# Spectrum copies side by side with another load order in front, and the last chunk in halves with down products by chunk and rank behind the loop

## The chip, the core and the metric

The kernel runs on one core of a Trainium2 chip. Five engines work side by side and meet only at semaphores: TensorE (PE in the profile; its weight loads are listed apart as PEld), VectorE (DVE), ScalarE (ACT), GpSimd (POOL) and SyncE (SP), which here issues the transfers. The metric is the time of one execution in microseconds (us), the median of several runs.

## The reference, cut to what matters

The input is 4 images of 32 x 32 pixels with 64 channels; the spectral part takes image rows for channels, columns for latitudes and the 64 channels for longitudes.

```python
x = x + spherical_conv(ln(x), weights, pct, w)         # rfft, x pct*w, product per (l, m), x pct, irfft
t = tokens(x)
t = t + moe_ffn(ln(t), gate_w, gate_b, w1, w2, w3)     # 16 experts, silu(h1)*h2, best two weighted
x = image(t)
x = x + conv3x3(ln(x), magnitude_aware(w) * mask)      # scale = mean|w| per filter
t = tokens(x)
logits = mean(t', axis=1) @ Wr + br                    # t' = ln(t); one choice of 2 of 8 experts per image
u = w_dense @ (gelu(t' @ W1 + b1) @ W2 + b2) + t'
t = t + ln(u) * gamma + beta
```

`magnitude_aware` needs the mean of |w| over all taps and input channels, so the convolution's kernel waits for a reduction over the whole weight.

## The kernel before, in words

Each engine has one instruction stream, written out by hand, with counting semaphores. The 32 image rows are handled in four chunks of 8 (`PAIR` = 8 tiles of 128 tokens x 64 channels), numbered 0 to 3.

**Front.** Per chunk: input, a norm (`A0` to `A3`), turn, DFT on TensorE. Then 32 modes m of a forward Legendre product into `PA` (L535), 64 x 128 each. `PA` is copied into the operand `Lb` (in `regL`), at first zeroed, whose index order is (l, m, q, x): ScalarE makes eight copies of 32 x 512 values (L906), VectorE eight. The mode products (L575, the line names are those of the profile) are 2 halves `hi` of 32 modes m with 4 degrees each; a product loads 32 columns of `Lb` as weights and streams 64 columns of `Wm`. `Wm[0..3]` serve the first half, `Wm[4..7]` the second. SyncE loads them in this order: input, `pct_fwd`, `quad`, `pct_inv`, `Wm` 0 to 3, and, once the DFT is through, the two convolution weights `cvr` and `cvm`, then `Wm` 4 to 7. Between the halves TensorE sums `cvsum` over partitions (L564); VectorE's and GpSimd's `cvsc`, `conv_signs`, `conv_kernel` (L301, L309) build the convolution's kernel `cva` from it. `legendre_back` (L545) runs from the second half on, behind every eight modes. The front ends for TensorE when the five weight peaks `amax` (L319) are there and it turns them (L552).

**Loop.** 64 steps of the 16-expert network, from about 82 to 281 us, each with a gate row loaded and broadcast.

**Behind the loop.** Chunk 3 of the tokens leaves the loop, gets its norm `X3`, is split into two float16 parts, turned by TensorE and copied by ScalarE into three shifted copies (`LAST_SHIFTS`, L1007); `conv_last` multiplies them with the nine taps (L667). VectorE adds the convolution to the tokens and makes the norms `L2` and `L3` of chunks 2 and 3; `rmean` are the tokens' weights in the mean, from `L3`'s reciprocal alone; the mean goes into `routing`, which chooses two experts for each of four images (`taken`, `tws`). TensorE then computes `ffn_hidden(0..15)` (L824, L825, two matmuls each: the experts' first product for a quarter of the tokens), ScalarE the gelus (L1110), TensorE `ffn_down` (L838) and the residual (L830), and VectorE sums, scales and norms (`summed` L1561, `scaled` L1567, `normed` L1575, `finish` L1581; the power is GpSimd's, L1158) chunks Z0 to Z3, which are stored one after the other. `add_beta` (L1206) is GpSimd's.

`keep_clock(n)` issues n matmuls of 128 x 128 on the identity into a spare part of `PA`; `KEEP` names the places and counts.

## Time and profile before

| | |
|---|---|
| median of 3 runs | 347.44 us (347.32 to 347.49) |
| profiled execution, its own time | 346.52 us |
| its span in the profile | 344.4 us |
| PE busy | 289.8 us in 2751 matmuls |
| DVE busy | 257.3 us |
| POOL busy | 211.7 us |
| ACT busy | 190.4 us |

The profiled execution's own time is 2.1 us longer than its span. "Busy" counts an engine's instructions and not its waits, so a share of the span says how full an engine is, not whether it decides the time. The clock that the throttle granted to TensorE is a share of full speed (1.00 is 2.4 GHz, 0.50 is 1.2 GHz); the mean over the span is 0.958. The names in a row are output, inputs, sizes (partitions x elements) and number of instructions.

### The profile page before, as it was taken

The numbers are of one execution on the slowest core, as the hardware profiler recorded it, in microseconds if no ns is written. First come the engines' busy times: TensorE is split into PE (matmuls) and PEld (weight loads), VectorE is DVE, ScalarE is ACT, GpSimd is POOL, SyncE is SP. The second block draws the span as 40 slices with busy tenths as digits, with TensorE's granted clock in tenths as the row PEclk, the third lists the DMA queues.
The fourth block names the chain that finished last, engine by engine and source line by source line (L and its number), as shares of the span: only waits on it lengthen the run. The fifth ranks groups of instructions, "written<-read, shape, count | busy, mean of one in ns | idle before, by whom it ended". The sixth has DMA issues, their size and how long they took to land.

```text
span 344.4 us, 7320 instructions
## 1 busy us (share of the span) xinstructions
PE 289.8 (84%) x2751; PEld 148.6 (43%) x2751; DVE 257.3 (75%) x489; ACT 190.4 (55%) x286; POOL 211.7 (61%) x189
## 2 busy tenths in 40 slices
PE   4646588659999798998998998998999997989940
PEld 4546577525323232432542332453323365875540
DVE  7788256899899877989568889657997557776166
ACT  6798236944565355554635554735455743468551
...
GB/s 188 421 417 400 156 144 74 1 4 299 371 219 33 251 246 184 183 125 8 279 245 149 171 126 11 225 272 135 113 182 61 2 0 3 2 0 3 4 5 122
DMA packets 14539, 50.21 MB, mean 146 GB/s; under 512 B 2472, under 2 KB 3240, under 8 KB 13096
## 3 DMA queue, kind: packets, MB, share of 16 engines
...
q8 instruction: 22, 0.36, 0.4%
...
## 4 chain that ended last, share of the span: by engine, by line
PE 45%; DVE 12%; ACT 4%; issue 3%; POOL 1%; DVEq 0%; ACTq 0%; POOLq 0%
PE PC L709 13%; PE PA L690 7%; PE PA L691 5%; PE PA L699 4%; PE PA L700 4%; PE PC L656 3%; DVE regU L1471 2%; PE PC L699 2%; PE PC L700 2%; PE PC L838 1%; ACT Wm L1049 1%; DVE regT L1575 1%; PE PC L614 1%; DVE stats L1266 1%; DVE res L1415 1%
## 5 line engine op out<-in xcount | busy, mean ns | idle before, releaser
L1194 POOL TENSOR_TENSOR regL<-regU,Wm 128x512 f32<-128x512 f32 x114 | 150.8, 1352 | 51.1 <-DMA Wm<-gate_rows 22.2
L1049 ACT ACTIVATE Wm<-PA,inv 128x512 f32<-128x512 f32 x128 | 87.0, 687 | 87.9 <-PE PA L691 84.1
L1471 DVE SCALAR_TENSOR_TENSOR regU<-PA,inv,Wm 128x512 f32<-128x512 f32 x86 | 63.0, 744 | 26.1 <-ACT Wm L1049 23.2
L709 PE MATMUL PC<-regL,w 128*64 128x512 f32 x256 | 68.6, 616 | 2.8 <-ACT regL L999 1.8
L690 PE MATMUL PA<-regL,w1s 128*128 128x512 f16 x128 | 49.3, 385 | 2.3 <-ACT Wm L1049 2.3
L691 PE MATMUL PA<-regL,w1s 128*128 128x512 f16 x128 | 48.8, 381 | 0.0
L1471 DVE SCALAR_TENSOR_TENSOR regU<-PC,inv,Wm 128x512 f32<-128x512 f32 x42 | 31.2, 744 | 12.1 <-ACT Wm L1049 11.2
L690 PEld LDWEIGHTS PA<-regL,w1s 128*128 128x128 f16 x128 | 12.6, 99 | 56.5 <-ACT Wm L1049 47.4
L699 PE MATMUL PA<-regL,w2s 128*128 128x512 f16 x86 | 32.9, 382 | 2.5 <-DVE regU L1471 2.1
L700 PE MATMUL PA<-regL,w2s 128*128 128x512 f16 x86 | 32.8, 382 | 0.0
L709 PEld LDWEIGHTS PC<-regL,w 128*64 128x64 f32 x256 | 12.9, 134 | 30.0 <-issue 23.8
L1158 POOL TENSOR_TENSOR stats<-stats,mhalf 128x8 f32<-128x8 f32 x10 | 16.9, 1686 | 0.8
L699 PE MATMUL PC<-regL,w2s 128*128 128x512 f16 x42 | 15.9, 379 | 0.3 <-DVE regU L1471 0.2
L700 PE MATMUL PC<-regL,w2s 128*128 128x512 f16 x42 | 15.9, 379 | 0.0
L691 PEld LDWEIGHTS PA<-regL,w1s 128*128 128x128 f16 x128 | 12.6, 98 | 5.2
L699 PEld LDWEIGHTS PA<-regL,w2s 128*128 128x128 f16 x86 | 8.4, 98 | 14.3 <-DVE regU L1471 4.0
L1483 DVE TENSOR_TENSOR regL<-regU,Wm 128x512 f32<-128x512 f32 x12 | 13.8, 1152 | 0.4
L1157 POOL TENSOR_SCALAR stats<-stats 128x8 f32<-128x8 f32 x10 | 3.0, 296 | 17.3 <-DVE stats L1273 17.0
L656 PEld LDWEIGHTS PC<-cvs,regG 128*128 128x128 f16 x207 | 11.9, 98 | 3.1 <-issue 2.4
L656 PE MATMUL PC<-cvs,regG 128*128 128x128 f16 x207 | 12.5, 219 | 0.6 <-DVE res L1415 0.6
L700 PEld LDWEIGHTS PA<-regL,w2s 128*128 128x128 f16 x86 | 8.5, 98 | 9.6 <-issue 0.2
L521 PE MATMUL PA<-early_sb 128*128 128x128 f32 x88 | 12.2, 295 | 0.0
...
## 6 DMA issues: line engine op xcount, KB each, us to landing
...
```

Of the source, the lines that this page charges most:

```text
L521: mm(PA[:, 3 * CH:3 * CH + P], eye[:, :], eye[:, :], start=True, stop=True)
L656: last = mm(M1[:, i * P:(i + 1) * P], XC[dw][:, t0 + i + dh, :], cvs[:, tap].rearrange("p a c -> p (a c)"), start=(tap == 0), stop=(tap == ...
L690: mm(h1p[u % 2], w1s[:, 0, ws], x, start=True, stop=False)
L691: mm(h1p[u % 2], w1s[:, 1, ws], x, start=False, stop=True).then_inc(h1_ready, 1)
L699: mm(h2p[u % 3], w2s[:, 0, ws], x, start=True, stop=False)
L700: mm(h2p[u % 3], w2s[:, 1, ws], x, start=False, stop=True).then_inc(h2_ready, 1)
L709: last = mm(yp[C * half:C * half + C, :], w3[:, e, :], hid[(2 * it + half) % HSL], start=(e == 0), stop=(e == E0 - 1))
L1049: acti(ssb[u % 4], h1p[u % 2], ACT.Silu, scale=inv[:, S_W1:S_W1 + 1]).then_inc(silu_ok, 1)
L1158: nc.gpsimd.tensor_tensor(rstd[i], var[i], mhalf[:, :], ALU.pow).then_inc(ln_rs, 1)
L1194: nc.gpsimd.tensor_tensor(hid[u % HSL], tsb[u % 4], gbc[it % RING][:, half * CH:(half + 1) * CH], ALU.mult).then_inc(hid_ok, 1)
L1471: v.scalar_tensor_tensor(out=tsb[u % 4], in0=h2p[u % 3], scalar=inv[:, S_W2:S_W2 + 1], in1=ssb[u % 4], op0=ALU.mult, op1=ALU.mult).then_in ...
L1483: v.tensor_tensor(hid[u % HSL], tsb[u % 4], gbc[it % RING][:, half * CH:(half + 1) * CH], ALU.mult).then_inc(hid_dve, 1)
```

## The change

In front, `Lb` is laid out as (m, q, x, l), so that the eight degrees l of one spectrum copy are neighbours. The copies are made for groups of 8 modes instead of 16 (16 of 32 x 256 on each engine), and the Legendre products run in two halves of that order, each signalled by itself. The mode products' weights, 32 columns, lie 8 floats apart in this layout. SyncE's order changes: `quad` ahead of input chunks 1 to 3, `pct_inv` behind `Wm` 0 to 3, `Wm` 4 to 7 ahead of the convolution's weights. Six `keep_clock` matmuls stand between the halves of the mode products, and the sum over `cvsum` stands behind mode 15 of the second half, where it stood between the halves. The inverse table is copied after the spectra.

Behind the loop the last chunk X3 is scaled, split, turned and shifted in two halves (`half_out`, `half_low`, and `turn_last` and `shifted_last` with one bank each), and the norms `L2` and `L3` are made in parts as tokens come (`ln_a_part`, `sq_part`). The token weights are made from each norm as soon as its reciprocal is there (`token_weights`, `rmean[0]` and `rmean[1]`), and GpSimd's `add_beta` and low half of chunk 2 stand behind them. The choice's products are shared out: GpSimd does images 0 and 1 of both ranks, VectorE 2 and 3. The copy of the third expert product moves from ScalarE to VectorE. The down products go one chunk c and rank k at a time, eight groups of 32. The last chunk Z3 is normed and stored in two halves, and chunk 2 is finished by GpSimd.

```diff
-KEEP = {"DFT": 8, "L1": 12, "X3": 6, "conv": 4, "L2": 8, "choice": 6}
+KEEP = {"DFT": 8, "modes": 6, "L1": 16, "X3": 2, "L2": 6, "choice": 2}
...
-        Lb = regL[:, :].rearrange("p (l m q x) -> p l m q x", l=LP, m=NM, q=LQ)
+        Lb = regL[:, :].rearrange("p (m q x l) -> p m q x l", l=LP, m=NM, q=LQ)
...
-        cgroups = [(0, 4), (4, 3), (7, 4), (11, 4), (15, 4), (19, 4), (23, 1), (24, 4), (28, 4)]
+        cgroups = [(0, 4), (4, 3), (7, 4), (11, 4), (15, 4), (19, 4), (23, 4), (27, 3), (30, 2)]
...
+        def spectrum_of(g, r, q):
+
+            p0, f0 = C * (g % 2) + 32 * r, 2 * CH * (g // 2)
+            return PA[p0:p0 + 32, f0:f0 + 2 * CH].rearrange("p (m b l) -> p m b l", m=8, b=B)[:, :, :, q * LP:(q + 1) * LP]
+
+        def spread_to(g, r, q):
+
+            return Lb[32 * q:32 * q + 32, 8 * g:8 * g + 8, q, r * B:(r + 1) * B, :]
...
+            def vector_rows(b, k):
+                v.tensor_scalar(f2x[:, b, k, :], f2[:, bass.ds(taken[b, k], 1), :].rearrange("p a c -> p (a c)"),
+                                tws[:, 2 * b + k:2 * b + k + 1], None, ALU.mult).then_inc(sel_ok1, 1)
...
+            v.tensor_copy(tws[:, 0:2 * B], RT[:, 24:24 + 2 * B]).then_inc(rt_ok, 1)
             v.tensor_copy(wdT[:, :], RT[0:E1, P:2 * P]).then_inc(rt_ok, 1)
-            v.tensor_copy(tws[:, 0:2 * B], RT[:, 24:24 + 2 * B]).then_inc(rt_ok, 1)
-            dve.wait_ge(rt_ok, 5)
-            for b in range(B):
-                v.tensor_scalar(f2x[:, b, 1, :], f2[:, bass.ds(taken[b], 1), :].rearrange("p a c -> p (a c)"),
-                                tws[:, 2 * b + 1:2 * b + 2], None, ALU.mult).then_inc(sel_ok1, 1)
+            dve.wait_ge(rt_ok, 4)
+            vector_rows(2, 0)
+            vector_rows(3, 0)
+            dve.wait_ge(xL_ps, 1)
+            v.tensor_copy(XT3[:, 3 * PAIR:, :].rearrange("p h k -> p (h k)"), ML).then_inc(xL_ok, 1)
             dve.wait_ge(rt_ps, 6)
             v.tensor_copy(bia[:, :], RT[:, 2 * P:2 * P + C]).then_inc(rt_ok, 1)
+            vector_rows(2, 1)
+            vector_rows(3, 1)
             dve.wait_ge(rt_ok, 6)
-            for k in (2, 3, 0, 1):
+            for k in (0, 1, 3, 2):
                 tokens = xh3[:, k * PAIR:(k + 1) * PAIR, :]
                 v.tensor_tensor(tokens, tokens, bia[:, :].unsqueeze(1).to_broadcast([P, PAIR, C]), ALU.add).then_inc(bias_ok, 1)
...
+            sp.dma_start(quad[:, :], t["quad"]).then_inc(leg_in, 16)
             for k in range(1, NT // PAIR):
                 load_input(k)
             sp.dma_start(pfw, t["pct_fwd"]).then_inc(leg_in, 16)
-            sp.dma_start(quad[:, :], t["quad"]).then_inc(leg_in, 16)
-            sp.dma_start(piv, t["pct_inv"]).then_inc(piv_in, 16)
 
             def modes(lp):
                 sp.dma_start(Wm[lp][:, :], t["modes"][lp]).then_inc(wm_in[lp], 16)
 
             for lp in range(4):
+                modes(lp)
+            sp.dma_start(piv, t["pct_inv"]).then_inc(piv_in, 16)
+            for lp in range(4, LP):
                 modes(lp)
             sp.wait_ge(xf_ps, 4)
             sp.dma_start(cvr, t["conv_w"]).then_inc(conv_in, 16)
             sp.dma_start(cvm, t["conv_m"]).then_inc(conv_in, 16)
-            for lp in range(4, LP):
-                modes(lp)
...
-            for i in range(4):
-                sp.wait_ge((fin_pool, fin_dve)[i // 2], i % 2 + 1)
+            for i in range(3):
+                sp.wait_ge(fin_pool, i + 1)
                 sp.dma_start(out[:, i * PAIR:(i + 1) * PAIR, :], res[:, i * PAIR:(i + 1) * PAIR, :]).then_inc(out_done, 16)
-            sp.wait_ge(out_done, 64)
+            for i in range(2):
+                part = slice(3 * PAIR + 4 * i, 3 * PAIR + 4 * i + 4)
+                sp.wait_ge(fin_dve, i + 1)
+                sp.dma_start(out[:, part, :], res[:, part, :]).then_inc(out_done, 16)
+            sp.wait_ge(out_done, 80)
...
-                    m = mh * (NM // 2) + i
+                    m = i // 8 * 16 + mh * 8 + i % 8
                     last = mm(PA[C * mh:C * mh + C, i * P:(i + 1) * P],
                               XF[:, 2 * m:2 * m + 2, :].rearrange("p r c -> p (r c)"),
                               PB[:, m, :, :].rearrange("p b l -> p (b l)"), start=True, stop=True)
-            last.then_inc(spec_ps, 1)
+                if i % 8 == 7:
+                    last.then_inc(spec_ps, 1)
...
+                    keep_clock(KEEP["modes"])
...
-                    if hi == 0 and m % 16 == 0:
-                        pe.wait_ge(spec_a, m // 16 + 1)
-                        pe.wait_ge(spec_d, m // 16 + 1)
+                    if hi == 0 and m % 8 == 0:
+                        pe.wait_ge(spec_a, m // 8 + 1)
+                        pe.wait_ge(spec_d, m // 8 + 1)
                     for lo in range(GL):
                         lp = hi * GL + lo
                         last = mm(px[32 * lo:32 * lo + 32, m * C:(m + 1) * C],
-                                  Lb[:, lp, m].rearrange("p q x -> p (q x)"), Wm[lp][:, m * C:(m + 1) * C],
+                                  Lb[:, m, :, :, lp].rearrange("p q x -> p (q x)"), Wm[lp][:, m * C:(m + 1) * C],
...
+                    if hi == 1 and m == 15:
+                        pe.wait_ge(ones_ok, 1)
+                        pe.wait_ge(cv_abs, 1)
+                        mm(PA[:, 3 * CH:3 * CH + C], ones[:, :], cvsum[:, :], start=True, stop=True).then_inc(cv_ps, 1)
...
-            pe.wait_ge(ln_xh, ln_use["L2"] + 1)
-            token_sum(2)
-            pe.wait_ge(rmean_ok, 1)
-            for j in range(PAIR):
-                last = mm(RT[0:C, 0:B], xc[ln_set["L3"]][:, j, :], rmean[:, j, :], start=False, stop=(j == PAIR - 1))
+            for i, u in enumerate(("L2", "L3")):
+                pe.wait_ge(rmean_ok, i + 1)
+                for j in range(PAIR):
+                    last = mm(RT[0:C, 0:B], xc[ln_set[u]][:, j, :], rmean[i][:, j, :], start=False,
+                              stop=(i == 1 and j == PAIR - 1))
             last.then_inc(rt_ps, 1)
             pe.wait_ge(rt_ok, 1)
             mm(RT[0:B, 8:16], meanT[:, :], wr[:, :], start=True, stop=True).then_inc(rt_ps, 1)
-            turn("L2")
             pe.wait_ge(rt_ok, 2)
             mm(RT[0:B, 16:24], ones[0:B, 0:B], rt[:, 2, :], start=True, stop=True).then_inc(rt_ps, 1)
+            turn("L2")
...
-            for n in range(4):
+                                  start=(c < 3 and k == 0 and j == 0), stop=(k == 1 and j == PAIR - 1))
+                if k == 1:
+                    last.then_inc(fy_ps, 1)
+
+            for n in range(6):
                 ffn_hidden(n)
             pe.wait_ge(rt_ok, 3)
             mm(RT[:, 24:24 + 2 * B], ones[0:B, :], rt[:, 10, :], start=True, stop=True).then_inc(rt_ps, 1)
             mm(RT[0:E1, P:2 * P], rt[:, 9, :], spread[:, :], start=True, stop=True).then_inc(rt_ps, 1)
-            ffn_hidden(4)
-            ffn_hidden(5)
+            ffn_hidden(6)
             pe.wait_ge(rt_ok, 5)
             mm(RT[:, 2 * P:2 * P + C], wdT[:, :], f2b[:, :], start=True, stop=True).then_inc(rt_ps, 1)
-            ffn_hidden(6)
             ffn_hidden(7)
-            pe.wait_ge(m0_free, m0_use["L2"] + 1)
             pe.wait_ge(ysb_ok, NP_)
             ffn_down(0, 0)
+            pe.wait_ge(m0_free, m0_use["L2"] + 1)
             pe.wait_ge(xL_ok, 1)
-            for n in range(8, 12):
-                ffn_hidden(n)
+            ffn_hidden(8)
+            ffn_hidden(9)
+            ffn_down(1, 0)
+            ffn_hidden(10)
+            ffn_hidden(11)
             ffn_down(0, 1)
-            ffn_residual(2)
+            ffn_hidden(12)
+            ffn_hidden(13)
+            ffn_down(1, 1)
+            ffn_hidden(14)
+            ffn_hidden(15)
+            ffn_down(2, 0)
             pe.wait_ge(rt_ok, 6)
-            ffn_residual(3)
-            for n in range(12, 16):
-                ffn_hidden(n)
-            ffn_down(1, 0)
-            ffn_down(1, 1)
+            ffn_residual()
+            ffn_down(2, 1)
+            ffn_down(3, 0)
+            ffn_down(3, 1)
...
+            for n in range(4):
                 gelu(n)
-                if n in (13, 15):
-                    sq_z((n - 13) // 2)
+            xt3_out(2)
+            for n in range(4, 16):
+                gelu(n)
+                if n in (11, 13):
+                    sq_z((n - 11) // 2)
             load_root()
...
+            pool.wait_ge(rmean_ok, 2)
             add_beta(0)
+            split_low_(2)
             add_beta(1)
...
+            def token_weights(i, u):
+
+                r = rstd[ln_set[u]]
+                dve.wait_ge(ln_rs, ln_use[u] + 1)
+                step(v.reciprocal(r, r))
+                v.tensor_tensor(rmean[i], wide(r, B), tab[:, C_MEAN:C_MEAN + B].unsqueeze(1).to_broadcast([P, PAIR, B]),
+                                ALU.mult).then_inc(rmean_ok, 1)
+
+            ln_a_part("L2", 0, 7, l2_xc)
             centre_down()
             add_conv(6)
-            ln_a("L2", tiles(2))
+            ln_a_part("L2", 7, 8, ln_xc)
+            ln_a_part("L3", 0, 3, l3_xc)
+            ln_b("L2")
             add_conv(7)
-            ln_b("L2")
+            ln_a_part("L3", 3, 6, l3_xc)
             add_conv(8)
-            ln_a("L3", tiles(3))
-            ln_c("L2", hk(2))
+            ln_a_part("L3", 6, 8, ln_xc)
+            token_weights(0, "L2")
             ln_b("L3")
-            i3 = ln_set["L3"]
-            dve.wait_ge(ln_rs, ln_use["L3"] + 1)
-            step(v.reciprocal(rstd[i3], rstd[i3]))
-            v.tensor_tensor(rmean, wide(rstd[i3], B), tab[:, C_MEAN:C_MEAN + B].unsqueeze(1).to_broadcast([P, PAIR, B]),
-                            ALU.mult).then_inc(rmean_ok, 1)
-            v.tensor_tensor(hk(3), xc[i3], wide(rstd[i3]), ALU.mult).then_inc(ln_xh, 1)
+            token_weights(1, "L3")
+            for u, k in (("L2", 2), ("L3", 3)):
+                i = ln_set[u]
+                v.tensor_tensor(hk(k), xc[i], wide(rstd[i]), ALU.mult).then_inc(ln_xh, 1)
             routing(dve, step)
...
+            def last_half(part):
+
+                i = ln_set["Z3"]
+                s = slice(3 * PAIR + 4 * part, 3 * PAIR + 4 * part + 4)
+                v.tensor_tensor(zf[:, s, :], zf[:, s, :], wide(rstd[i][:, rows_of(part)]), ALU.mult).then_inc(z3_half, 1)
+                dve.wait_ge(z3_half, part + 1)
+                v.tensor_tensor(res[:, s, :], res[:, s, :], zf[:, s, :], ALU.add).then_inc(fin_dve, 1)
 
             summed(0)
             ln_b("Z0")
+            summed(1)
             scaled(0)
-            summed(1)
             ln_b("Z1")
             step(scaled(1))
             normed(0)
+            summed(2)
             normed(1)
             ln_b("Z2")
             step(scaled(2))
+            ln_b("Z3")
             normed(2)
-            ln_b("Z3")
             step(scaled(3))
-            finish(2)
-            normed(3)
-            finish(3)
+            dve.wait_ge(beta_ok, 4)
+            dve.wait_ge(ln_rs, ln_use["Z3"] + 1)
+            step(v.reciprocal(rstd[ln_set["Z3"]], rstd[ln_set["Z3"]]))
+            last_half(0)
+            last_half(1)
```

On TensorE, the middle of the front, from the Legendre products to the second half of the modes. Before (L535 Legendre, L575 mode products, L564 the sum over `cvsum`, L545 the inverse Legendre):

```order
L535 MATMUL PA<-regU,regF 64x128 x32
L575 MATMUL PC<-Wm,regL 32x64 x128
L564 MATMUL PA<-cvsum,ones 128x64
L575 MATMUL PA<-Wm,regL 32x64 x64
L545 MATMUL PC<-regG,regU 64x128 x16
L575 MATMUL PA<-Wm,regL 32x64 x32
L545 MATMUL PC<-regG,regU 64x128 x16
```

After, with L549, L588, L600 and L560 as the same four, and L535 now `keep_clock`:

```order
L549 MATMUL PA<-regU,regF 64x128 x32
L588 MATMUL PC<-Wm,regL 32x64 x128
L535 MATMUL PA<-early_sb 128x128 x6
L588 MATMUL PA<-Wm,regL 32x64 x64
L560 MATMUL PC<-regG,regU 64x128 x16
L600 MATMUL PA<-cvsum,ones 128x64
L588 MATMUL PA<-Wm,regL 32x64 x32
L560 MATMUL PC<-regG,regU 64x128 x16
```

The sum over `cvsum` has moved behind 64 mode products and 16 inverse Legendre products of the second half, and six `keep_clock` matmuls are new at its old place.

On TensorE at the end of the routed network, before (L824, L825 hidden, L838 down, L830 residual):

```order
L825 MATMUL PA<-regL,Wm 128x512
L838 MATMUL PC<-regG,regU 32x64 x64
L830 MATMUL PC<-regF,early_sb 128x512 x2
L824 MATMUL PA<-regL,Wm 128x512
L825 MATMUL PA<-regL,Wm 128x512
...
L838 MATMUL PC<-regG,Wm 32x64 x128
```

After (L860, L861 hidden, L877 down, L866 residual):

```order
L877 MATMUL PC<-regG,regU 32x64 x32
L860 MATMUL PA<-regL,Wm 128x512
L861 MATMUL PA<-regL,Wm 128x512
...
L877 MATMUL PC<-regG,Wm 32x64 x32
L866 MATMUL PC<-regF,early_sb 128x512
L877 MATMUL PC<-regG,Wm 32x64 x96
```

The down products stood in groups of 64 for one rank of two chunks, the last two behind all hidden products; now a group of 32 stands between pairs of hidden products, and 32, a residual product and 96 at the end. In the profile each of these products, as each mode product, is two instructions.

On VectorE at the end, before (L1567 scaled, L1574 reciprocal, L1575 normed, L1581 finish, L1273 the sum of squares):

```order
L1575 TENSOR_TENSOR regT<-regT,stats 128x512 x2
L1273 TENSOR_REDUCE stats<-sq 128x8
L1567 TENSOR_TENSOR regT<-PC,gam 128x512
L1574 RECIPROCAL stats<-stats 128x8
L1575 TENSOR_TENSOR regT<-regT,stats 128x512
L1273 TENSOR_REDUCE stats<-Wm 128x8
L1567 TENSOR_TENSOR regT<-PC,gam 128x512
L1581 TENSOR_TENSOR res<-res,regT 128x512
L1574 RECIPROCAL stats<-stats 128x8
L1575 TENSOR_TENSOR regT<-regT,stats 128x512
L1581 TENSOR_TENSOR res<-res,regT 128x512
```

After (L1691 scaled, L1698 and L1725 reciprocals, L1699 normed, L1705 and L1707 a half of Z3, normed and added, L1352 the sum of squares):

```order
L1699 TENSOR_TENSOR regT<-regT,stats 128x512
L1352 TENSOR_REDUCE stats<-sq 128x8
L1691 TENSOR_TENSOR regT<-regT,gam 128x512
L1352 TENSOR_REDUCE stats<-Wm 128x8
L1698 RECIPROCAL stats<-stats 128x8
L1699 TENSOR_TENSOR regT<-regT,stats 128x512
L1691 TENSOR_TENSOR regT<-PC,gam 128x512
L1725 RECIPROCAL stats<-stats 128x8
L1705 TENSOR_TENSOR regT<-regT,stats 128x256
L1707 TENSOR_TENSOR res<-res,regT 128x256
L1705 TENSOR_TENSOR regT<-regT,stats 128x256
L1707 TENSOR_TENSOR res<-res,regT 128x256
```

The last two passes of 512 elements per chunk have become two pairs of 256 for Z3, and the norm of Z2 now stands between the two reductions and their reciprocals, with no add of chunk 2 on this engine.

## Rows read from the trace of the kernel before

**Rows 1.** Timeline, engines beside TensorE in front: start us, us, engine, line, operation, idle.

```profile
21.51 8.47 ACT L906 ACTIVATE regL<-PA 32x512 f32<-32x512 f32 x8 [0.43 <-PE PA L535]
...
24.84 1.66 POOL L301 TENSOR_SCALAR regT<-regT 128x576 f32<-128x576 f32 x1 [8.14 <-DMA regT<-in_conv_m]
...
30.00 1.22 DVE L1339 TENSOR_REDUCE cvsum<-regT 128x64 f32<-128x576 f32 x1
...
34.82 2.14 POOL L309 TENSOR_SCALAR regT<-regT 128x576 f32<-128x576 f32 x1 [5.09 <-DVE cvsc L1349]
...
51.19 0.74 DVE L319 TENSOR_REDUCE amax<-regT 128x1 f32<-128x576 f32 x1
...
53.38 3.41 DVE L319 TENSOR_REDUCE amax<-Wm 128x1 f32<-128x2048 f32 x2 [1.45 <-DMA Wm<-in_w]
```

**Rows 2.** Stretches: busy us (count) by engine, TensorE clock, DMA share, GB/s.

```profile
28.00:30.00 2.00, 1.04 (x57) 0.88 (x48) 1.96 (x2) 1.97 (x2) 1.65 (x2) 0.90 1.01 422
...
39.00:40.00 1.00, 0.00 (x0) 0.00 (x0) 0.00 (x0) 0.00 (x0) 0.92 (x2) 0.50 0.00 0
```

**Rows 3.** Timeline, TensorE in front; in brackets the idle time before.

```profile
30.12 1.50 PE L575 MATMUL PC<-Wm,regL 128*32 128x64 f32 x90 [1.08 <-ACT regL L906]
...
34.92 2.33 PE L575 MATMUL PA<-Wm,regL 128*32 128x64 f32 x87 [0.53 <-DMA Wm<-in_modes]
...
40.65 1.38 PE L575 MATMUL PA<-Wm,regL 128*32 128x64 f32 x41 [3.40 <-issue]
41.96 3.66 PE L545 MATMUL PC<-regG,regU 128*64 128x128 f32 x32
...
46.58 1.97 PE L545 MATMUL PC<-regG,regU 128*64 128x128 f32 x32
...
57.26 0.27 PE L552 MATMUL PC<-early_sb,amax 128*5 128x128 f32 x1
```

**Rows 4.** Timeline, from the last turned chunk to the chosen experts.

```profile
293.92 2.80 ACT L1007 ACTIVATE regG<-PC 128x1024 f16<-128x1024 f16 x3 [0.79 <-PE PC L614]
...
295.00 4.80 PE L667 MATMUL PA<-cvs,regG 128*128 128x128 f16 x81 [0.17 <-ACT regG L1007]
...
305.32 0.19 DVE L1549 TENSOR_TENSOR lg<-stats,early_sb 128x32 f32<-128x32 f32 x1
...
305.60 1.53 POOL L1206 TENSOR_TENSOR xs<-regF,xs 128x512 f16<-128x512 f32 x1 [9.40 <-DVE lg L1549]
...
309.64 0.15 DVE L376 FIND_INDEX8 ridx<-rt 4x8 uint32<-4x8 f32 x1
```

**Rows 5.** Timeline, the second expert stage.

```profile
309.42 2.65 PE L521 MATMUL PA<-early_sb 128*128 128x128 f32 x12
...
312.60 1.45 ACT L1110 ACTIVATE regU<-PA,f1bx,inv 128x512 f32<-128x512 f32 x2 [0.70 <-PE PA L825]
...
317.85 1.99 PE L838 MATMUL PC<-regG,regU 128*32 128x64 f32 x128
...
323.53 1.98 PE L830 MATMUL PC<-regF,early_sb 128*128 128x512 f32 x4
...
331.57 0.91 PE L838 MATMUL PC<-regG,Wm 128*32 128x64 f32 x49 [0.83 <-issue]
```

**Rows 6.** Timeline, the end.

```profile
331.98 2.09 POOL L1158 TENSOR_TENSOR stats<-stats,mhalf 128x8 f32<-128x8 f32 x1
...
334.10 1.74 DVE L1575 TENSOR_TENSOR regT<-regT,stats 128x512 f32<-128x512 f32 x1 [1.53 <-POOL stats L1158]
...
340.79 0.69 DVE L1581 TENSOR_TENSOR res<-res,regT 128x512 f32<-128x512 f32 x1
```

**Rows 7.** The page's list of DMA queues: packets, MB, share of 16 engines.

```profile
q8 instruction: 22, 0.36, 0.4%
```

**Rows 8.** One line's instructions (count, ns min/median/max).

```profile
L1280 DVE TENSOR_TENSOR xh<-Wm,stats x5: 692/1181/1749, 86.9 to 290.9; 128x512 f32<-128x512 f32 x5
```

**Rows 9.** Stretches, ahead of the second expert stage; columns as in rows 2.

```profile
309.50:311.50 2.00, 2.00 (x12) 2.00 (x11) 0.85 (x7) 1.87 (x4) 0.26 (x2) 0.50 0.00 0
```

280 lines of the change are left out of this document (171 added, 109 removed).

## Prediction

> **What bounds the kernel now.** I read the table of stretches first, for the DMA share and the granted clock, then the timeline of the front (to 82 us) and of everything behind the expert loop (from 276 us), and last the page's chain. The loop between them, 82 to 281 us, keeps its instructions and its order; nothing there is forecast to move, so the change is worth what the front and the tail are worth.
>
> In front, the reader should see TensorE wait for data and then limp. The spectrum copies on ScalarE (and eight like them on VectorE) run from 21.51 to 29.98 us at 1.06 us each [rows 1]. The first half of the mode products could not end before that, but the second half was held by something else: it began at 34.92, when the last mode weights had landed, with the DMA engines full all the while at 422 GB/s [rows 2, 3]. After 87 of the 128 instructions ahead of the first inverse Legendre block (a product is two in the trace) it stopped for 3.40 us with no releaser named and no wait in the code at that place; in that hole the DMA engines were idle for at least a microsecond and the granted clock stood at 0.50, that is 1.2 GHz [rows 2, 3]. It came back slow: 41 instructions in 1.38 us, 33.6 ns each, against 16.7 ns for the 90 at 30.12, and the first inverse Legendre block took 3.66 us against 1.97 for the next [rows 3]. The front ends for TensorE at 57.26, where it turns the weights' peaks [rows 3], and VectorE's last peak, ready at 56.79 [rows 1], is there by chance at the same time.
>
> In the tail no engine is full; it is a chain of handovers. The points to remember: convolution products 295.00 to 299.80, token weights at 305.51, experts chosen at 309.79 [rows 4], first gelu 312.60, first down products 317.85, last down products at 332.48 [rows 5], GpSimd's second power at 334.07, last VectorE operation at 341.48 [rows 6].
>
> **The front, term by term.** *Load order.* The two convolution weights (128x576 floats each, 0.59 MB together) go from ahead of the mode weights 4 to 7 to behind them. At 422 GB/s [rows 2] that is 1.4 us: the second half starts at 33.5 instead of 34.92. The other reorderings (the inverse Legendre table behind modes 0 to 3, the small quadrature load earlier) shift what is not waited for. The copies themselves, now 16 of half the size per engine and 8 floats long in a row on both sides, gain nothing by themselves: even at half of 1.06 us each they run from about 19.6 (half of the Legendre products is now enough to start them) to 28.1, and cover is there until 33.5. If the loads landed earlier than I think, this cover would be what is paid.
>
> *The hole.* Instructions come to TensorE in packets of 16 KB (0.36 MB in 22) [rows 7]. My reading is that the next packet was late behind the weight traffic. In the new program six keep-clock matmuls and a wait of about 5 us lie between the two halves, so the packet wanted at 77 instructions into the second half has some 8 us to arrive instead of 7. I take 0.7 us of the 3.40 as left; bounds 0 and 3.40. Gain 2.7.
>
> *Clock.* The wait before the second half stays long enough that I expect 1.2 GHz at its start: 128 instructions at 33.6 ns are 4.3 us, where 2.33 and 1.38 were spent (loss 0.6); the first Legendre block is then halfway between 3.66 and 1.97 (gain 0.85) [rows 3]; the moved sum product costs 0.2. Together 0.05 gained, taken as 0.
>
> *Weight loads.* This term speaks against the change. With l innermost, the 32 columns that a mode product loads lie 32 bytes apart; before, they were neighbours. No strided weight load is in this trace. The nearest row is VectorE reading the same convolution weights at a step: 1.22 us, against 0.74 for as many elements in a row [rows 1], a factor of 1.65. Applied to 16.7 ns it gives 28 ns, which is below the 33.6 of the slow clock, so only the 128 instructions behind pay: 1.4 us. Bounds: nothing, or twofold in both parts, 2.2 + 4.3 = 6.5. I take 1.4. The first half pays too, but it ends some 5 us before its cover does.
>
> The Trainium skill (Advanced Engine Details and Errata, SBUF Cachelines) says that accesses which each touch a new 16-byte line are slower than those that hit the same line again. By that rule, read as a halved rate, the sum would be 5.1 us worse than mine at most. The strided VectorE row agrees in direction, at 1.65 instead of 2.
>
> *GpSimd's chain.* The convolution weights now land when the modes did, 34.9. Three sign steps of at most 1.66 us [rows 1] end at 39.9; the sum that the kernel steps wait for is ready at about 40.4 (it waits for the fifth combination, 37.2, and a reduction of 1.22); five steps of at most 2.14 + 4 x 1.66 end by 49.2; peaks of 0.74 and 3.41 [rows 1] by 53.4. TensorE's own path gives 57.26 - 1.4 - 2.7 + 1.4 = 54.6, so this chain is hidden, but it caps the gain at 3.9.
>
> Front: **-2.7 us**, between -3.9 and +2.4.
>
> **The tail, term by term.** *Last chunk in halves.* Three shifted copies of 0.93 us stood before 295 [rows 4]; with halves the first is 0.5 us long and starts 0.7 earlier, so the 81 products run 293.2 to 298.0. VectorE then never waits: from 292.5 it has ten and a quarter passes of 512 elements at 0.69 [rows 6] and about 25 instructions with 0.15 of fixed share each [rows 4], 10.8 us, so both token weights are ready at 303.3 instead of 305.51: -2.2.
>
> *To the choice.* GpSimd now adds beta and takes its low half between 303.3 and 308, where VectorE makes the normed tokens of two chunks instead of one. VectorE operations with both inputs in SBUF and GpSimd's exclude one another here: the same operation takes 692 ns or up to 1749 [rows 8], and GpSimd's took 1.53 at 305.60 [rows 4]. One collision costs up to 1.26; between none and three I take one: the choice is 1.0 earlier (308.8).
>
> *To the first gelu.* Twelve keep-clock instructions at 0.22 us held TensorE until 312.07 although the choice fell at 309.79 [rows 4, 5]; four remain. First gelu about 311.4: -1.2.
>
> *Down products by chunk and rank.* ScalarE no longer copies a 1024-element block between the second and the third gelu (VectorE does, ahead of its bias sums). Down products of one chunk and rank are 64 instructions, 1.0 us, half of 1.99 [rows 5]; the first can start at 315.2 when the fourth gelu and the first rows of both engines are in. From there TensorE has eight of them, eight hidden pairs, one residual product instead of two (1.98 for two [rows 5]) and few waits: chunk 1 is summed at 321.9, chunk 3 at 328.0, where 332.48 was.
>
> *The end.* Before, the two last chunks came out together at 332.48 and VectorE waited for the second power at 334.07, then worked 7.4 us without a pause [rows 6]. Now the second power hangs on chunk 1: from 321.9, a sum, a square, a reduction, a GpSimd step and a power of up to 2.09 [rows 6], with a scaling before it, end at 327.2. Behind it VectorE has one product that meets GpSimd's finish (1.74 as at 334.10), two reductions, two scalings of which one meets GpSimd again (1.3), one product, two reciprocals and four half operations: 8.5 us, 335.7 against 341.48. The last store is half as large; I count nothing for it.
>
> Tail: **-5.8 us**, between -4.5 and -7.7.
>
> Sum -8.5 us. The profiled execution took 346.52, 0.92 below the median of the runs, 347.44; so 338.0 on its scale, **338.9** on that of the median.
>
> **Rivals.** *The mode products stay slow:* the hole is only moved (+2.7), or the weight loads double (+0.8 at the fast clock alone, +5.1 in all). For it speaks the strided row, against it the slow clock, which hides part. About 341.7. *Everything fits:* no cost for strided loads, no late packet, GpSimd always in VectorE's gaps. Front -3.9 by the cap, tail -7.7: 335.8. *The clock stays low (slower):* the keep-clock matmuls before the experts go from 8 + 6 to 6 + 2, and four before the convolution go. From 309.5 to 311.5 the granted clock was 0.50, 1.2 GHz, behind the small products of the routing, with TensorE busy on the keep-clock matmuls throughout [rows 9]. If it then stays at 1.2 GHz through the experts, the eight down pieces and the residual, 9.0 us at 2.4 GHz, take 18, and the gain of 8.5 is gone; it decides only if nearly all of that work runs slow. Against it: here it was fast again by the first down products, 64 of whose instructions took 1.0 us. 348. *Nothing of it is on the path,* so no change: only if both stages were hidden behind the loop, and the loop waits for the front's last peak.
>
> **How the numbers follow.** Forecast 0.48 (337.0 to 340.6 on its own), slow mode products 0.25, everything fits 0.19, clock low 0.06, no change 0.02. A range from 335.2 to 342.6 leaves out the clock case and the ends of the two next to the forecast. 0.2% (0.7 us) is about what tells a change from none here; faster 0.92, same 0.02, slower 0.06.
>
> **What would show it.** In the profile after: the second half of the mode products starting near 33.5 and a hole of under 1 us in it; weight loads of the modes longer than before, or not; the peak turned near 54.6; token weights 2 us earlier, relative to the loop's end, and a VectorE operation of over 1.2 us beside GpSimd's beta; four gelus before any copy; the last down product some 4.5 us earlier than the tail's shift alone, and VectorE's last stretch still full. I would be wrong if the hole is no late packet and comes back, if strided weight loads cost threefold, or if the tail's VectorE operations meet GpSimd's at every turn (each 1.26).

## The result, and the profile after

The changed kernel takes 341.99 us (341.39 to 343.92, 4 runs) where the kernel before takes 347.38 (346.43 to 347.49): a ratio of 0.9875, 95% interval 0.983 to 0.992. It is faster, by 4.3 us (ratio) to 5.4 us (medians): half to two thirds of the 8.5 us that were forecast. The profiled execution took 342.10 us.

The page of the kernel after, its head:

```profile
span 340.3 us, 7342 instructions
...
PE 290.9 (85%) x2741; PEld 147.6 (43%) x2741; DVE 262.6 (77%) x513; ACT 188.2 (55%) x300; POOL 211.8 (62%) x186
```

The timeline of the kernel after, in front (start, duration, engine, line; the bracket is the idle time ahead and what ended it). L588 are the mode products, L535 the keep-clock products, L560 the inverse Legendre products, L567 the turned peaks, L330 VectorE's 5 x 5 product with the peaks, L572 its spreading on TensorE, L1254 and L1257 GpSimd's zeroing of the convolution's border, L1269 its first product with a gate row, L660 the last turn of the expert loop:

```profile
27.31 0.64 PE L588 MATMUL PC<-Wm,regL 128*32 128x64 f32 x25 [0.52 <-DVE regL L1376]
31.82 1.30 PE L588 MATMUL PC<-Wm,regL 128*32 128x64 f32 x39 [3.87 <-issue]
33.05 2.93 PE L535 MATMUL PA<-early_sb 128*128 128x128 f32 x12
35.91 2.44 PE L588 MATMUL PA<-Wm,regL 128*32 128x64 f32 x128
39.17 1.97 PE L560 MATMUL PC<-regG,regU 128*64 128x128 f32 x32 [0.82 <-DVE regU L1416]
...
53.74 0.93 POOL L1254 MEMSET regG<- 128x128 f16 x6 [3.69 <-PE PA L605]
54.21 0.27 PE L567 MATMUL PC<-early_sb,amax 128*5 128x128 f32 x1 [0.54 <-DVE amax L322]
54.73 1.28 POOL L1257 MEMSET regG<- 128x136 f16 x2
54.84 1.18 DVE L330 TENSOR_SCALAR q<-early_sb,q 5x5 f32<-5x5 f32 x1
56.08 0.38 PE L572 MATMUL PC<-q,ones 5*128 5x5 f32 x2 [1.59 <-DVE q L330]
57.74 2.07 PE L766 MATMUL PA<-late_sb,Wm 128*128 128x128 f32 x8
...
81.31 2.50 POOL L1269 TENSOR_TENSOR regL<-regU,Wm 128x512 f32<-128x512 f32 x2 [25.31 <-DMA Wm<-gate_rows]
...
285.45 0.66 PE L660 MATMUL PC<-early_sb,regL 128*128 128x128 f32 x4 [0.70 <-ACT regL L1044]
```

The rows of the kernel before that answer to the lower half (L1182 is GpSimd's zeroing, L327 VectorE's 5 x 5 product, L331 an operation behind its spreading, L729 the turned blocks of L766, L1194 the gated product, L643 the last turn):

```profile
57.88 0.26 DVE L327 TENSOR_SCALAR q<-early_sb,q 5x5 f32<-5x5 f32 x1
58.19 0.38 PE L557 MATMUL PC<-q,ones 5*128 5x5 f32 x2 [0.66 <-DVE q L327]
58.49 1.30 POOL L1182 MEMSET regG<- 128x136 f16 x2
58.81 1.01 DVE L331 TENSOR_SCALAR amaxr<-amaxr 128x5 uint32<-128x5 uint32 x1
60.05 1.16 PE L729 MATMUL PA<-late_sb,Wm 128*128 128x128 f32 x8 [0.25 <-ACT Wm L1015]
...
82.00 2.50 POOL L1194 TENSOR_TENSOR regL<-regU,Wm 128x512 f32<-128x512 f32 x2 [22.20 <-DMA Wm<-gate_rows]
...
285.90 0.66 PE L643 MATMUL PC<-early_sb,regL 128*128 128x128 f32 x4 [0.70 <-ACT regL L999]
```

The timeline of the kernel after, behind the loop. L1288 is GpSimd's beta, L1675 VectorE's normed tokens of chunk 3, L362 a 4 x 8 product of the routing, L379 the choice, L860 hidden products, L388 rows of the third expert product on VectorE, L877 down products, L1233 GpSimd's second power, L1699 the product that waits for it:

```profile
303.06 1.58 POOL L1288 TENSOR_TENSOR res<-res,bet 128x512 f32<-128x512 f32 x1 [16.41 <-DVE lg L1657]
303.44 1.75 DVE L1675 TENSOR_TENSOR regF<-Wm,stats 128x512 f32<-128x512 f32 x1
306.17 1.71 POOL L1288 TENSOR_TENSOR res<-res,bet 128x512 f32<-128x512 f32 x1
306.86 1.04 DVE L362 TENSOR_SCALAR rt<-rt,rc 4x8 f32<-4x8 f32 x1
309.14 0.15 DVE L379 FIND_INDEX8 ridx<-rt 4x8 uint32<-4x8 f32 x1
310.73 0.63 PE L860 MATMUL PA<-regL,Wm 128*128 128x512 f16 x1
316.43 0.46 DVE L388 TENSOR_SCALAR regG<-regL,tws 128x64 f32 x2
317.79 1.10 PE L877 MATMUL PC<-regG,regU 128*32 128x64 f32 x64
323.80 1.10 PE L877 MATMUL PC<-regG,regU 128*32 128x64 f32 x64
327.78 2.09 POOL L1233 TENSOR_TENSOR stats<-stats,mhalf 128x8 f32<-128x8 f32 x1
329.90 1.74 DVE L1699 TENSOR_TENSOR regT<-regT,stats 128x512 f32<-128x512 f32 x1 [0.17 <-POOL stats L1233]
331.62 0.86 PE L877 MATMUL PC<-regG,Wm 128*32 128x64 f32 x43 [1.43 <-issue]
337.55 0.42 DVE L1707 TENSOR_TENSOR res<-res,regT 128x256 f32<-128x256 f32 x1
```

Laid beside [rows 3 to 6], the two executions stand so (the forecast column adds the front's 2.7 to the marks behind it):

| mark, us | before | after | change | forecast |
|---|---|---|---|---|
| second half of the modes starts | 34.92 | 35.91 | +0.99 | -1.4 |
| peaks turned | 57.26 | 54.21 | -3.05 | -2.7 |
| GpSimd's first gated product | 82.00 | 81.31 | -0.69 | -2.7 |
| last turn of the loop | 285.90 | 285.45 | -0.45 | -2.7 |
| experts chosen | 309.79 | 309.29 | -0.50 | -3.7 |
| first down product | 317.85 | 317.79 | -0.06 | -5.4 |
| GpSimd's second power ends | 334.07 | 329.87 | -4.20 | -9.6 |
| last down product ends | 332.48 | 332.48 | 0 | -7.2 |
| last VectorE operation ends | 341.48 | 337.97 | -3.51 | -8.5 |
| span | 344.4 | 340.3 | -4.1 | -8.5 |

So the front gained what was forecast at the peaks and lost most of it on the way to the loop. The tail gained 3.75 us, counted from the loop's end, up to GpSimd's second power, where 6.9 were forecast. The last down product did not come earlier, but the end does not hang on it: VectorE waits for the power and then works without a pause, and its last operation ends 8.10 us behind the power here and 8.10 to 8.12 us behind it in the eleven other profiled executions with the new tail.

### The profile page after: what moved, and what is told of

Its sections match the earlier page's. It is cut to its first block, busy times and chain, and to the rows that moved or that the text cites. A ratio compares the mean times of both kernels' runs of the same rounds, so it can differ in the third digit from the quotient of the medians.

```text
span 340.3 us, 7342 instructions
## 1 busy us (share of the span) xinstructions
PE 290.9 (85%) x2741; PEld 147.6 (43%) x2741; DVE 262.6 (77%) x513; ACT 188.2 (55%) x300; POOL 211.8 (62%) x186
## 4 chain that ended last, share of the span: by engine, by line
PE 45%; DVE 12%; ACT 4%; issue 3%; POOL 1%; DVEq 0%; ACTq 0%; POOLq 0%
PE PC L746 13%; PE PA L727 7%; PE PA L728 6%; PE PA L736 4%; PE PA L737 4%; PE PC L673 4%; DVE regU L1554 2%; PE PC L736 2%; PE PC L737 2%; PE PC L631 1%; POOL stats L1233 1%; ACT regU L1184 1%; DVE stats L1352 1%; PE PC L877 1%; ACT Wm L1102 1%
## 5 line engine op out<-in xcount | busy, mean ns | idle before, releaser
L1269 POOL TENSOR_TENSOR regL<-regU,Wm 128x512 f32<-128x512 f32 x114 | 150.2, 1347 | 54.6 <-DMA Wm<-gate_rows 25.3
L1554 DVE SCALAR_TENSOR_TENSOR regU<-PA,inv,Wm 128x512 f32<-128x512 f32 x86 | 62.9, 744 | 24.7 <-ACT Wm L1102 22.1
L746 PE MATMUL PC<-regL,w 128*64 128x512 f32 x256 | 68.6, 616 | 2.8 <-ACT regL L1044 2.8
L746 PEld LDWEIGHTS PC<-regL,w 128*64 128x64 f32 x256 | 12.9, 135 | 30.0 <-issue 22.6
L1288 POOL TENSOR_TENSOR res<-res,bet 128x512 f32<-128x512 f32 x4 | 5.8, 1464 | 19.2 <-DVE lg L1657 16.4
L1233 POOL TENSOR_TENSOR stats<-stats,mhalf 128x8 f32<-128x8 f32 x10 | 16.9, 1686 | 0.8
L304 POOL TENSOR_SCALAR regT<-regT 128x576 f32<-128x576 f32 x1 | 1.7, 1658 | 18.5 <-DMA regT<-in_conv_m 18.5
```

What stands on the lines that cost most here:

```text
L746: last = mm(yp[C * half:C * half + C, :], w3[:, e, :], hid[(2 * it + half) % HSL], start=(e == 0), stop=(e == E0 - 1))
L1233: nc.gpsimd.tensor_tensor(rstd[i], var[i], mhalf[:, :], ALU.pow).then_inc(ln_rs, 1)
L1269: nc.gpsimd.tensor_tensor(hid[u % HSL], tsb[u % 4], gbc[it % RING][:, half * CH:(half + 1) * CH], ALU.mult).then_inc(hid_ok, 1)
L1288: nc.gpsimd.tensor_tensor(r, r, bet[:, :].unsqueeze(1).to_broadcast([P, PAIR, C]), ALU.add).then_inc(beta_ok, 1)
L1554: v.scalar_tensor_tensor(out=tsb[u % 4], in0=h2p[u % 3], scalar=inv[:, S_W2:S_W2 + 1], in1=ssb[u % 4], op0=ALU.mult, op1=ALU.mult).then_in ...
```

## The experiments

Two questions were open: who takes the front's 3 us between the peaks and the loop, and who takes the tail's between the token weights and the second power. Ratios are to the kernel before on the same chip, with 95% intervals. Single executions of one kernel differed by 1.4 to 7.5 us here, so causes are read from marks inside the profiles and the times only as a second witness.

**The two parts apart.** Two kernels: the hunks of the front alone, and those behind the loop alone, beside the changed kernel. Their keep-clock counts, front alone first:

```diff
-KEEP = {"DFT": 8, "L1": 12, "X3": 6, "conv": 4, "L2": 8, "choice": 6}
+KEEP = {"DFT": 8, "modes": 6, "L1": 12, "X3": 6, "conv": 4, "L2": 8, "choice": 6}
...
+KEEP = {"DFT": 8, "L1": 16, "X3": 2, "L2": 6, "choice": 2}
```

> The changed kernel as it is, timed again as the common measure of the runs beside it: 0.984 to 0.990 of the kernel before, 342 to 343.5 us. If the profile repeats the first one, the turned peaks stand 3.0 us earlier than before, the last expert step only 0.4 to 0.7 us earlier, and the last down product at the same time as before (332.5).

> Only the front of the change (layout, copies, load order, keep-clock between the mode halves), the tail as before. Theory A, the front's gain is lost on the way into the expert loop: peaks turned about 3 us earlier, the first gated product on GpSimd 0.7 earlier, the end 0.4 to 0.7 earlier, ratio 0.998 to 0.999. Theory B, the front is worth what it gives at the peaks, and the tail of the changed kernel lost it again: 2.5 to 3 us, ratio 0.991 to 0.993.

> Only the part behind the loop, the front as before. Theory A: it holds nearly the whole gain, 3.6 to 4.9 us, ratio 0.986 to 0.990, and with the front alone it adds up to the changed kernel. Theory B: 1.5 to 2.5 us, ratio 0.993 to 0.996.

Measured: 0.989 (0.985 to 0.993), front alone 0.9952 (0.992 to 0.998), tail alone 0.9896 (0.986 to 0.993). The front alone lies between the theories, the tail alone at the edge of A's range; their gains add up to 5.3 us where the changed kernel has 3.8, which the intervals allow. In the profile of the front alone the peaks turn at 53.51, the first gated product comes at 80.85 and the last turn at 284.99, 0.91 earlier than before: A, for that execution. Two expectations missed: the changed kernel's time, 343.8 us, lies 0.3 above the range given for it, and its last turn was not earlier but at 286.93, 1.0 later than before. Its loop took 206.1 us from the first gated product to the last turn instead of 204.1; of that, more below.

The tail alone showed what I had not asked. In its profiled execution (340.67 us; the eight runs took up to 345.87) the old front turned the peaks at 53.54, as early as the new one. The stop in the second half was there, but the clock behind it was not low:

```profile
39.21 0.80 PE L590 MATMUL PA<-Wm,regL 128*32 128x64 f32 x41 [3.20 <-issue]
39.94 1.97 PE L560 MATMUL PC<-regG,regU 128*64 128x128 f32 x32
```

Those 41 instructions took 0.80 us where [rows 3] have 1.38, and the first Legendre block 1.97 where they have 3.66. The execution that I forecast from was one in which the clock had fallen to 1.2 GHz; part of the front's 3 us is a gain over such executions alone. In three profiled executions the old front turned the peaks at 57.26, 53.54 and 52.51, the new front, in the eight in which nothing of it but the zeroing was altered, at 53.02 to 54.25: that it gains anything at this mark on the average is not shown.

**Zeroing behind the scales.**

```diff
             pool.wait_ge(z_ps, 4)
+            pool.wait_ge(scale_ok, 1)
             for dw in range(3):
```

> The changed kernel, with GpSimd's zeroing of the convolution's border rows held back until VectorE has made the scales (it is needed only some 100 us later). Theory A, it is this zeroing that makes VectorE's 5 x 5 product take 1.18 us instead of 0.26 and lets TensorE's clock fall in the wait: the product back to 0.3, the gates turned 0.9 to 1.8 us earlier than in the changed kernel, the end 0.5 to 1.8 us earlier. Rival, the gate rows' transfers pace the first expert steps whatever the gates do: gates earlier, GpSimd's first gated product at the same time, the end within 0.3 us of the changed kernel.

Measured: 0.978 (0.9735 to 0.983), 339.46 us. The timeline of this kernel:

```profile
53.65 0.22 DVE L330 TENSOR_SCALAR q<-early_sb,q 5x5 f32<-5x5 f32 x1
55.24 0.93 POOL L1255 MEMSET regG<- 128x128 f16 x6 [6.38 <-DVE sc L337]
55.58 2.08 PE L766 MATMUL PA<-late_sb,Wm 128*128 128x128 f32 x8 [0.25 <-ACT Wm L1068]
78.54 2.51 POOL L1270 TENSOR_TENSOR regL<-regU,Wm 128x512 f32<-128x512 f32 x2 [21.02 <-DMA Wm<-gate_rows]
```

The product is back at 0.22 us. From the turned peaks (53.02 here) to the first gated product it is 25.5 us; in the changed kernel it was 27.1. Over all runs with the new front this distance is 26.6 to 27.3 us in the six profiled executions with early zeroing and 24.8 to 25.9 in the five with late zeroing; before it was 24.7. So the zeroing costs some 1.5 us here, by the means, and the rival that the gate rows' transfers set the pace does not hold. The half of theory A that speaks of the clock failed in this execution: the eight products ran at 1.2 GHz as in the changed kernel, 2.08 us (55.58). The time moved by more than this mark explains (3.8 us against 1 to 2.5), and the rest is inside the intervals.

**The same edit on the old front.**

> The front as before with the new part behind the loop, and the border rows zeroed late, as in the other run with that edit. It tells what the front of the change is worth when nothing falls on VectorE's 5 x 5 product. Theory A, the front is worth 2 to 3 us then: this one 0.985 to 0.988, against 0.978 with the new front. Rival, the old front gains as much from the late zeroing (its 5 x 5 scale operation took 1.01 us beside the zeroing, where 0.17 is its free time): 0.978 to 0.982.

Measured: 0.9846 (0.979 to 0.990), six runs from 339.0 to 346.5. The operation of 1.01 us named there is the 128 x 5 one behind the spread. The ratio is at the edge of A's range, and 2.3 us above the new front with the same edit, but the two intervals overlap. Its profiled execution had the full clock in the first Legendre block (1.97 us) and turned the peaks at 52.51; from there to the first gated product it took 25.5 us, with the early zeroing on the old front 25.3, so by this mark the old front does not gain from the edit. What the new front is worth on the average stays open: 2.3 us by this pair, 0.2 by the changed kernel beside the tail alone, 1.7 by the front alone.

**Beta behind the choice,** alone and with the late zeroing.

```diff
             pool.wait_ge(rmean_ok, 2)
-            add_beta(0)
             split_low_(2)
-            add_beta(1)
...
+            add_beta(0)
+            add_beta(1)
             pool.wait_ge(f2_in, 16)
```

> The changed kernel, with GpSimd's additions of beta to chunks 0 and 1 moved from between the token weights and the choice to behind its bias copies, and the low half of chunk 2 left where it is. Theory A, VectorE's operations with two inputs in SBUF wait for GpSimd's there: the normed tokens of chunk 3 back to about 0.7 us from 1.75, the small 4 x 8 product back to 0.22 from 1.04, the experts chosen 1.2 to 1.9 us earlier counted from the last turn of the expert loop (22.0 to 22.6 us behind it where the changed kernel has 23.84), and the end as much earlier, ratio 0.983 to 0.986 beside 0.989. Rival, the lost time only moves: the choice waits for the low half of chunk 2 and TensorE instead, or the later additions push GpSimd's powers back at the end; within 0.4 us of the changed kernel.

> Both waits of VectorE for GpSimd taken away: border rows zeroed behind the scales, and beta added behind the bias copies. If both theories hold, their gains add: some 1.2 to 1.9 us faster than the run with the late zeroing alone (0.978 of the kernel before), ratio 0.972 to 0.976.

Measured: 0.982 (0.977 to 0.987) alone, 0.9806 (0.976 to 0.985) both. VectorE in the run with beta late alone:

```profile
303.33 0.68 DVE L1675 TENSOR_TENSOR regF<-Wm,stats 128x512 f32<-128x512 f32 x1
304.94 1.32 DVE L370 TENSOR_TENSOR regG<-regF,regG 128x512 f16<-128x512 f32 x1 [0.16 <-ACT regG L929]
306.36 0.22 DVE L362 TENSOR_SCALAR rt<-rt,rc 4x8 f32<-4x8 f32 x1
307.81 0.15 DVE L379 FIND_INDEX8 ridx<-rt 4x8 uint32<-4x8 f32 x1
```

Both long operations are back at their free times. From the last turn of the loop to the choice it is 22.61 us in both kernels, where the changed kernel has 23.84 and 23.82 and the kernel before 23.89: 1.2 us, the lower end of the forecast, since L370, which still meets GpSimd's low half, now took 1.32 instead of 0.86. With both edits the last VectorE operation ends 51.34 us behind the last turn, in the changed kernel 52.5 to 52.7: the gain reaches the end. With beta late alone it did not in the profiled execution (53.04): the clock, low there until 313 in the changed kernel, was up at first and fell at the first down products, which took 1.94 us instead of 1.10. The times do not add: both edits together are no faster than the late zeroing alone. In the profiled execution of both, the loop took 205.8 us, in that of the zeroing alone 203.8.

**No keep-clock between the mode halves, and, in a second kernel, none behind the DFT.**

```diff
-KEEP = {"DFT": 8, "modes": 6, "L1": 16, "X3": 2, "L2": 6, "choice": 2}
+KEEP = {"DFT": 8, "modes": 0, "L1": 16, "X3": 2, "L2": 6, "choice": 2}
...
+KEEP = {"DFT": 0, "modes": 6, "L1": 16, "X3": 2, "L2": 6, "choice": 2}
```

> The changed kernel without the six keep-clock products between the halves of the mode products, which took 2.93 us at the low clock. Theory A, they hold the second half back (35.9 where the last mode weights landed at about 33.5), but GpSimd's chain over the convolution's weights sets the peaks: second half 1.5 to 2.5 us earlier, peaks turned within 0.4 us of 54.2, time within 0.4 us of the changed kernel. Rival, they are on the path: peaks and end 1.5 to 2.5 us earlier.

> The changed kernel without the eight keep-clock products behind the DFT: 16 matrix instructions with their weight loads fewer ahead of everything else of TensorE's program. Theory A, the stops without a releaser are places in the program, where a new packet of instructions is waited for: the stop in the mode products comes 16 instructions later (41 into the fourth group of 64 where it was 25), the stop in the last down products too (165 of 192 where it was 149). Rival, they belong to the data (a weight or a table that lands): same places as before. The time moves by less than 1 us either way.

Measured: 0.9886 (0.982 to 0.995) without those between the halves, no difference from the changed kernel, as A had it; 0.9937 (0.990 to 0.997) without those behind the DFT, 1.6 us slower by the medians' ratio, with intervals that overlap. A's reason failed, though. The second half started at 34.55, but the peaks turned at 57.47. The profiled execution of the first took 346.14 us, 0.75 above its median, so only places are read from it: the stop in the second half is back, 2.63 us behind 88 instructions. The second kernel shows the rule, TensorE's timeline:

```profile
29.31 0.88 PE L588 MATMUL PC<-Wm,regL 128*32 128x64 f32 x41 [0.50 <-DVE regL L1376]
32.52 0.62 PE L588 MATMUL PC<-Wm,regL 128*32 128x64 f32 x23 [2.33 <-issue]
33.07 2.92 PE L535 MATMUL PA<-early_sb 128*128 128x128 f32 x12
35.92 1.97 PE L588 MATMUL PA<-Wm,regL 128*32 128x64 f32 x92
40.00 1.30 PE L588 MATMUL PA<-Wm,regL 128*32 128x64 f32 x36 [2.11 <-issue]
...
332.81 2.54 PE L877 MATMUL PC<-regG,Wm 128*32 128x64 f32 x165
337.01 0.64 PE L877 MATMUL PC<-regG,Wm 128*32 128x64 f32 x27 [1.66 <-issue]
```

With 16 instructions taken out ahead of everything, the first stop came behind 41 instead of 25, the one in the last down products behind 165 instead of 149. The stops are places in the program. The next one, in the second half, stands 23 + 12 + 92 = 127 instructions with their weight loads on. With the keep-clock products behind the DFT and between the halves the same place lies 76 instructions into the second half, and the changed kernel passed it without a stop (the run with late zeroing had one of 0.99 us there, the last run below one of 0.83).

**First down products earlier,** on the kernel with both late edits.

```diff
-            for n in range(6):
+            for n in range(4):
                 ffn_hidden(n)
...
             mm(RT[:, 2 * P:2 * P + C], wdT[:, :], f2b[:, :], start=True, stop=True).then_inc(rt_ps, 1)
+            pe.wait_ge(ysb_ok, NP_)
+            ffn_down(0, 0)
+            ffn_hidden(6)
             ffn_hidden(7)
-            pe.wait_ge(ysb_ok, NP_)
-            ffn_down(0, 0)
```

> The kernel with both late edits (border rows, beta), and the products that spread the routing weights moved ahead of hidden product 4, the first group of down products ahead of hidden product 6. Theory A, from the first hidden product to the last down product TensorE's own queue is the bound: the first down product starts 1 us or more earlier (7.1 us behind the first hidden product in the run with both late edits), the last one ends within 0.3 us of 21.6 us behind the first hidden product, the time within 0.4 us of 0.9806. Rival, the rows of the chosen experts come too late and hold the whole row of products back: first and last down product both 1 us or more earlier, ratio 0.977 or less.

Measured: 0.981 (0.977 to 0.986), as with both late edits. The first down product starts 5.8 us behind the first hidden one instead of 7.1, the last one ends 22.5 us behind it instead of 21.6 (0.4 of the difference is a longer stop in the last products). So the first down product was not what held the row back: GpSimd's second power, on which the end hangs, ended 19.65 us behind the first hidden product instead of 19.18. That the last one came even later missed my 0.3.

**The low half of chunk 3 behind the choice, and the convolution's peak last.**

```diff
-            dve.wait_ge(split_hi, split_use["L3"] + 1)
-            v.tensor_tensor(xsL[:, :, 1, :], xh3[:, 3 * PAIR:, :], xsL[:, :, 0, :], ALU.subtract).then_inc(xL_lo, 1)
             dve.wait_ge(rt_exp, 2)
...
             vector_bias(2, 0)
+            dve.wait_ge(split_hi, split_use["L3"] + 1)
+            v.tensor_tensor(xsL[:, :, 1, :], xh3[:, 3 * PAIR:, :], xsL[:, :, 0, :], ALU.subtract).then_inc(xL_lo, 1)
...
-            dve.wait_ge(cv_ok, 1)
-            magnitude(dve, S_CV)
...
             magnitude(dve, S_F1)
+            dve.wait_ge(cv_ok, 1)
+            magnitude(dve, S_CV)
```

> The kernel with both late edits, and VectorE's low half of chunk 3 (1.32 us there, between the routing's sum and its reciprocal) moved behind the choice, TensorE's turn of it behind hidden product 3. Theory: the choice comes about 1 us earlier again (21.6 us behind the last turn of the expert loop where both late edits gave 22.61), and the end 0.8 to 1.0 us earlier, ratio 0.976 to 0.979. Rival: the turn of chunk 3, now late, holds up the hidden products of the second half, and the end gains under 0.3 us.

> As the run with the low half behind the choice, and the convolution weight's peak taken last on VectorE instead of ahead of the two 1.70 us peaks. In the changed kernel GpSimd's chain over that weight ends at 50.05 us and the peaks behind it hold TensorE 0.54 us. Theory: the peaks turn 0.4 to 0.6 us earlier, TensorE's own queue then being the bound, and the end as much earlier, ratio 0.974 to 0.978. Rival: the two weights land later than 47 us, and nothing is gained.

TensorE's turn of chunk 3 moves with the first two hunks and is not shown in them. Measured: 0.976 (0.972 to 0.979) with the first two hunks, 0.973 (0.969 to 0.977) with all four. In the first the choice came 22.15 us behind the last turn (0.46 gained, not 1.0) and the first hidden product 0.9 earlier, but the last VectorE operation only 0.17: the rival, by that execution, while the ratio lies in the theory's range, so this stays open. In the second, TensorE's timeline:

```profile
50.80 1.42 PE L605 MATMUL PA<-early_sb,Wm 128*128 128x128 f32 x8
52.06 0.27 PE L567 MATMUL PC<-early_sb,amax 128*5 128x128 f32 x1
```

The peaks turn with no idle time in front of them, where the changed kernel waited 0.54 us for VectorE. At 52.06 they are 1.8 us earlier than in the first, more than the 0.4 to 0.6 expected; 1.4 of it was there when the second half started (34.34 against 35.71). With all four hunks and both late edits the kernel takes 337.59 us (337.31 to 338.67): faster than both kernels of this case.

## Why the prediction was wrong

The direction was right, the size was not: 4.3 to 5.4 us instead of 8.5. Worked out along the marks on which the end hangs, in the profiled execution: the front gave 2.25 us less than forecast at the loop's end, the choice 0.95 less, the way from there to GpSimd's second power 2.2 less; the stretch from there to VectorE's end gave 0.4 more and the store 0.6 more. -8.5 + 5.4 - 1.0 is the -4.1 of the span.

**The step that failed first: "the change is worth what the front and the tail are worth".** The 3.05 us at the peaks were 2.11 when the peaks were spread, 1.40 at VectorE's first sum behind it, 0.69 at the first gated product. GpSimd's zeroing follows the last turned block, and since the peaks now wait for VectorE it began 0.47 us ahead of them where it had begun 0.22 behind. So it fell on VectorE's 5 x 5 product, 1.18 us instead of 0.26, and TensorE stood idle meanwhile. Before, the same zeroing had met the operation behind the spread (58.81), 1.01 us where 0.17 is its free time, and TensorE did not wait for that one. Holding the zeroing back gave 1.0 us back at VectorE's first sum and 1.6 at the first gated product, in the one pair of profiles. The other part is the clock: the eight products at 57.74 ran at 1.2 GHz, 2.07 us instead of 1.16, and with the zeroing held back still took 2.08; why the clock falls there is open. I had listed GpSimd's chain over the convolution's weights and not what stood behind it on that engine. The Trainium skill (SBUF — State Buffer, Who interferes with whom) names copies and tensor_scalar among VectorE's operations that can take the port pair shared with GpSimd when their operands meet certain conditions, one side then blocking the other entirely; the 5 x 5 and the 4 x 8 operation are tensor_scalar, and the runs agree: the 5 x 5 one ended at 56.02, the zeroing at 56.01, and the one at 58.81 before ended at 59.82, the zeroing at 59.79.

**"One collision costs up to 1.26; between none and three I take one."** There were three: 1.75, 0.86 and 1.04 us for operations of 0.68, 0.68 and 0.22, together 2.1 us, on a gain of 2.1 at the token weights (302.92, which is 2.14 earlier counted from the last turn, against a forecast of 2.2). The choice gained 0.05 us. The run with beta late gave 1.2 of it back.

**"The first can start at 315.2 when the fourth gelu and the first rows of both engines are in."** It started at 317.79: 8.5 us behind the choice instead of 6.4, which is nearly all of the 2.2 that the second power lost. Hidden products 4 to 7, three small products and their register loads stand ahead of it in TensorE's own queue. The rows were late by the same queue: the products that spread the routing weights now stand behind hidden product 5, at 315.37 (314.05 before), so VectorE's rows began at 316.43 only. From the first hidden product to the last down product TensorE was idle for 2.25 of 21.75 us, 1.43 of them one stop, and the first five instructions ran at 1.2 GHz, 0.63 us instead of 0.38. I took the inputs' times for the start and forgot the queue. Starting the first down product earlier bought nothing; but ScalarE's gelus hold the queue too (hidden product 7 waited for one until 317.26), and how much is theirs was not separated. The stop of 1.43 us in the last down products, 0.83 in [rows 5], was no term of the sum; it lies behind the products on which the end hangs.

**What held.** The packet: the wait and the keep-clock products between the halves did give it its time (without those products the stop came back), and the stop of 3.40 us in the second half [rows 3] was gone, not only cut to 0.7. But the first half, now denser, met the same kind of stop, 3.87 us where it had been 1.65, and the keep-clock products behind it took 2.93 us at 1.2 GHz, so the second half started 1 us later than before and not 1.4 earlier; what the front won back came from the missing stop and the clock (1.97 instead of 3.66 us for the first Legendre block). That the peaks came out near the forecast, -3.05 against -2.7, is therefore luck in part: +0.99 instead of -1.4 up to the second half, -5.1 instead of -2.75 from there through the first Legendre block and the moved sum, +1.06 instead of +1.4 behind it. The chain of GpSimd that was to be hidden did set the peaks, by 0.54 us. Weight loads at a step cost less than the 28 ns taken, by the rows of one line after and before (min, median and max in ns):

```profile
L588 PEld LDWEIGHTS PA<-Wm,regL x256: 136/152/177, 35.9 to 45.5; 128*32 128x32 f32 x128
```

```profile
L575 PEld LDWEIGHTS PA<-Wm,regL x256: 106/110/178, 34.9 to 49.3; 128*32 128x32 f32 x128
```

A load takes 152 ns instead of 110, a factor of 1.38. The rule of the Trainium skill (Advanced Engine Details and Errata, SBUF Cachelines) agrees in direction; the 2 that was read into it does not. In the row of products it is 1.28 us for 64 at the full clock, 20 ns each where 17 were, some 0.4 us for the two last rows instead of the 1.4 taken. The copies did gain by themselves, which I had denied: sixteen on ScalarE took 6.20 us where eight twice as large took 8.47 [rows 1].

**The end** hung on the second power, as forecast, and VectorE's last stretch was full: 8.1 us behind the power instead of 8.5, with GpSimd met twice (1.74 and 1.38 us). The store in halves took 0.6 us off as well, which was counted at nothing.
